# Four-layer Fourier tower on one core: the activations R stored in blocks of 8 channels by 4 neighbouring x instead of 16 channels by 2

## The edit

`R` goes from (half, 32, 16, 2) to (half, 32, 8, 4): a 32x32 block holds 8 channel positions by 4 neighbouring x where it held 16 by 2, and a half is now a half of the channels where it was one image of the pair. Relus 0 and 1 write the first half and relus 2 and 3 the second, in pieces of four elements instead of two. The first transpose waits for two relus of its pair and the second for four. In `RT` the operand that `grow` reads lies in runs of 32 elements instead of 64; the number of matmuls and of columns stays. The tables that describe the layout of `G` (`gx_part`, `pick_out`, `same`, `rep`), the x gather at the end and the weights of `grow` follow it; the set-up has one more matmul and eight smaller products in place of four, and the table `cs` is 120 columns (61 KB) wider.

```diff
--- before.py
+++ after.py
@@ -24,7 +24,7 @@
 
 LAYOUT = [("ident", 128), ("row_inv", 64), ("col_inv", 64), ("x_col", 64), ("x_row", 224),
           ("col_fwd", 32), ("row_fwd", 96), ("w1_re", 2), ("w1_im", 2), ("sign", 1),
-          ("gx_part", 4), ("gy_row", 32), ("same", 16), ("rep", 128), ("pick_out", 128),
+          ("gx_part", 4), ("gy_row", 32), ("same", 8), ("rep", 256), ("pick_out", 128),
           ("gmodes", PM), ("quarter", 4), ("of_pair", BP),
           ("cos_q", 64), ("sin_q", 64), ("cos_k", 64), ("sin_k", 64), ("causal", 64), ("rank", 6), ("own", 16)]
 AT = {}
@@ -87,19 +87,19 @@
 
     xt, xv, yh, x0 = p // 32, p // 16 % 2, p // 8 % 2, p // 4 % 2
     xr = np.arange(4)
-    xg = 32 * (xr // 2) + 2 * (xr % 2) + (8 * xt + 4 * xv + x0)[:, None]
+    xg = 16 * xr + (4 * xt + 2 * xv + x0)[:, None]
     f["gx_part"][:] = grid[xg]
     f["gy_row"][:] = grid[32 * yh[:, None] + np.arange(32)]
 
-    k_yh, k_x0 = p // 32 % 2, p % 2
-    e = np.zeros((128, 2, 2, 2, 2))
-    for v in range(2):
-        e[p, v, v, k_yh, k_x0] = 1
-    f["same"][:] = e.reshape(128, 16)
-    r = np.zeros((C, 2, 2, 2, OG, 2))
+    k_yh, k_x1, k_x0 = p // 32 % 2, p // 2 % 2, p % 2
+    e = np.zeros((128, 2, 2, 2))
+    e[p, k_x1, k_yh, k_x0] = 1
+    f["same"][:] = e.reshape(128, 8)
+    r = np.zeros((C, 2, 2, 2, 2, 4, 4))
     for ch in range(C):
-        r[ch, ch % 2, :, ch // 2 % 2, ch // 4, :] = 1
-    f["rep"][:C] = r.reshape(C, 128)
+        h, og = ch // 2 % 2, ch // 4
+        r[ch, h, ch % 2, :, og // 4, og % 4, :] = 1
+    f["rep"][:C] = r.reshape(C, 256)
 
     fields = np.stack([np.tile(grid[:, None], (1, S)), np.tile(grid[None], (S, 1)), np.ones((S, S))])
     m = np.fft.fft2(fields.astype(np.float64))[:, kx][:, :, ky] / S
@@ -114,7 +114,7 @@
 
     g = np.zeros((128, 2, 2, 32))
     for xl in range(2):
-        g[p, yh, xl, 8 * xt + 4 * xv + 2 * xl + x0] = 1
+        g[p, yh, xl, 16 * xl + 4 * xt + 2 * xv + x0] = 1
     f["pick_out"][:] = g.reshape(128, 128)
     half = HR // 2
     theta = (1.0 / (np.float32(10000.0) ** (np.arange(half, dtype=np.float32) / np.float32(half)))).astype(np.float32)
@@ -181,8 +181,8 @@
         Zs = sb("Zs", K6, 2, 32)
         Zt = sb("Zt", C, 32)
         V = sb("V", 2, 512)
-        R = sb("R", 2, 32, 16, 2)
-        RT = sb("RT", 2, 2, 4, 2, 64)
+        R = sb("R", 2, 32, 8, 4)
+        RT = sb("RT", 2, 2, 4, 4, 32)
         US = sb("US", 2, 512)
         U = sb("U", 2 * NKY, C)
         XT = sb("XT", PM)
@@ -240,7 +240,7 @@
 
         def r_part(g):
 
-            return R[:].rearrange("p i g w x -> p w (i g) x")[:, 4 * g:4 * g + 4]
+            return R[:, g // 2].rearrange("p a w x -> p w a x")[:, 4 * (g % 2):4 * (g % 2) + 4]
 
         def zt_part(kyp):
 
@@ -257,7 +257,7 @@
 
         block = ctx.enter_context(nc.Block())
 
-        xg = x.rearrange("b (h t l z) (u y) o -> u z h l t b (y o)", h=2, t=8, l=2, u=2)
+        xg = x.rearrange("b (h l t z) (u y) o -> u z h l t b (y o)", h=2, l=2, t=8, u=2)
 
 
         Zf = Z[:].rearrange("p a b c d -> p (a b c d)")
@@ -363,7 +363,8 @@
                 a = mm(ps[0:32, 0, 4 * l:4 * l + 4], W("w2n")[0:32, 32 * l:32 * l + 32], W("q1T")[0:32, :], start=True, stop=True)
             a.then_inc(setup_pe, 1)
             pe.wait_ge(setup_dve, 1)
-            mm(ps[:, 1, 0:16], K("rep")[0:32, :], q1w2, start=True, stop=True)
+            for v in range(2):
+                mm(ps[:, 1, 16 * v:16 * v + 16], K("rep")[0:32, 128 * v:128 * v + 128], q1w2, start=True, stop=True)
 
             mm(ps[:, 2, 0:8], XT[0:32, 0:128], W("comps")[0:32, :], start=True, stop=True).then_inc(setup_pe, 1)
 
@@ -491,7 +492,7 @@
                 for v in range(2):
                     for xt in range(4):
                         a = mm(ps[32 * xt:32 * xt + 32, 5, 0:256], qs[:, v].rearrange("p a b -> p (a b)"),
-                               RT[:, :, :, xt, v, :], start=(v == 0), stop=(v == 1))
+                               RT[:, v, :, :, xt, :].rearrange("p i a y -> p (i a) y"), start=(v == 0), stop=(v == 1))
                 a.then_inc(pe_g, 1)
 
             def modes_w2(n):
@@ -723,7 +724,7 @@
                 act.wait_ge(pe_b, n + 1)
                 act.wait_ge(rt_ready, 2 * n)
                 for g in range(4):
-                    act.activation(r_part(g), ps[:, g, :].rearrange("p (w a x) -> p w a x", w=4, x=2), ACT.Relu).then_inc(r_ready, 1)
+                    act.activation(r_part(g), ps[:, g, :].rearrange("p (w a x) -> p w a x", w=4, x=4), ACT.Relu).then_inc(r_ready, 1)
 
             def us_copy(n):
                 act.wait_ge(pe_c, n + 1)
@@ -857,8 +858,9 @@
             cp(q1w2, ps[0:32, 0, 0:16]).then_inc(setup_dve, 1)
             ve.wait_ge(setup_pe, 2)
             for l in range(L):
-                tt(qs_all[:, l].rearrange("p v m q -> p (v m) q"), ps[:, 1, 4 * l:4 * l + 4].unsqueeze(1).to_broadcast([128, 16, 4]),
-                   K("same").unsqueeze(2).to_broadcast([128, 16, 4]), ALU.mult)
+                for v in range(2):
+                    tt(qs_all[:, l, v], ps[:, 1, 16 * v + 4 * l:16 * v + 4 * l + 4].unsqueeze(1).to_broadcast([128, 8, 4]),
+                       K("same").unsqueeze(2).to_broadcast([128, 8, 4]), ALU.mult)
             ve.wait_ge(T["w_ps"], 1)
             ve.wait_ge(wr_zero, 1)
             for i in range(2):
@@ -910,8 +912,8 @@
                 tt(dst, src, bz[:, bass.ds(l, 1)].rearrange("p a k c s -> p c (a k) s"), ALU.add).then_inc(zt_dve, 1)
 
             def turn_r(n, i):
+                ve.wait_ge(r_ready, 4 * n + 2 * i + 2)
                 if i == 0:
-                    ve.wait_ge(r_ready, 4 * n + 4)
                     ve.wait_ge(pe_g, n)
                 ve.transpose(RT[:, i].rearrange("p a b c d -> p (a b c d)"), R[:, i].rearrange("p a b c -> p (a b c)")).then_inc(rt_ready, 1)
```

## The computation

```python
h = conv1x1(concat([x, grid_x, grid_y]), p_w, p_b)          # (64, 32, 64, 64)
for i in range(4):
    x_ft = rfft2(h)                                         # only 24 x 12 modes are used
    y = irfft2(einsum("bixy,ioxy->boxy", x_ft, fw[i]))
    r = relu(conv1x1(y, w1_w[i], w1_b[i]))
    h = h + conv1x1(r, w2_w[i], w2_b[i])
h = conv1x1(relu(conv1x1(h, q1_w, q1_b)), q2_w, q2_b)       # (64, 64, 64)
# then attention + layer norm, mixture of experts + layer norm
```

## Baseline

| | |
|---|---|
| median of 3 runs | 1397.96 us (1395.6 to 1402.02) |
| the profiled execution | 1395.55 us, its span 1393.7 us |
| PE busy, mean granted clock | 1216.8 us (87% of the span), 0.951 |
| DVE busy | 821.4 us (59%) |
| ACT busy | 763.3 us (55%) |
| POOL busy | 194.8 us (14%) |
| chain that ended last, by engine | PE 73%, issue 9%, ACT 6%, POOL 4%, DVE 4% |
| load of the constant table `cs` | 825.5 KB, 7.7 us from issue to landing |

### Its profile

One profiled execution on the slowest core, in us unless ns is written; L12 is line 12 of the kernel. 1 busy time (PEld: TensorE's weight loads), 2 busy tenths in 40 slices (PEclk: granted clock), 3 DMA queues, 4 the chain that ended last, 5 costly groups with the idle time before them and its releaser, 6 DMA issues.

```text
span 1393.7 us, 86599 instructions
## 1 busy us (share of the span) xinstructions
PE 1216.8 (87%) x39118; PEld 768.4 (55%) x39118; DVE 821.4 (59%) x1386; ACT 763.3 (55%) x1424; POOL 194.8 (14%) x245
## 2 busy tenths in 40 slices
PE   3879999997699999986999999958999999587896
PEld 2645666665456666645566565545666656244353
DVE  4636666665356666652566666635666666437398
ACT  3346666664366666643666666625666666213343
POOL 0001111110001111100011111000000103940000
PEclk9989999999899999996999999989999999887798
DMA  5020000000300000003000000016100000000000
GB/s 204 29 112 0 0 0 0 0 0 3 139 0 0 0 0 0 0 2 139 1 0 0 0 0 0 0 27 85 15 0 0 0 0 6 7 1 1 0 8 23
DMA packets 41880, 27.99 MB, mean 20 GB/s; under 512 B 39896, under 2 KB 41048, under 8 KB 41304
## 3 DMA queue, kind: packets, MB, share of 16 engines
q1 hardware_dynamic: 41816, 26.99, 6.6%
HBM read 25.93 MB, written 1.05 MB: 19 GB/s over the span
## 4 chain that ended last, share of the span: by engine, by line
PE 73%; issue 9%; ACT 6%; POOL 4%; DVE 4%; DVEq 0%; POOLq 0%
PE ps L439 11%; PE ps L426 10%; PE ps L451 10%; PE ps L462 9%; PE ps L493 9%; PE ps L483 8%; ACT V L720 6%; PE ps L506 4%; PE ps L524 3%; PE ps L666 2%; PE ps L660 2%; PE ps L685 2%; POOL G L1227 1%; POOL fws L1222 1%; POOL G L1225 1%
## 5 line engine op out<-in xcount | busy, mean ns | idle before, releaser
L726 ACT ACTIVATE R<-ps 128x512 f32<-128x512 f32 x512 | 269.9, 618 | 140.5 <-PE ps L451 140.5
L916 DVE STREAM_TRANSPOSE RT<-R 128x1024 f32<-128x1024 f32 x256 | 317.1, 1240 | 0.0
L1178 POOL COPY Zs<-Z 128x288 f32 (+1 forms) x128 | 95.0, 742 | 917.6 <-PE ps L426 857.1
L930 DVE TENSOR_TENSOR G<-G,ps 128x256 f32 (+1 forms) x128 | 53.9, 421 | 244.6 <-PE ps L493 244.6
L451 PE MATMUL ps<-V,cs 24*64 24x512 f32 x2048 | 145.9, 622 | 36.1 <-ACT V L720 36.1
L731 ACT COPY US<-ps 128x512 f32<-128x512 f32 x256 | 137.6, 589 | 70.9 <-PE ps L462 70.9
L720 ACT COPY V<-ps 128x512 f32<-128x512 f32 x256 | 137.4, 589 | 70.5 <-PE ps L439 70.5
L426 PE MATMUL ps<-w1c,Zs 64*32 64x64 f32 x12288 | 155.3, 228 | 15.2 <-issue 8.4
L439 PE MATMUL ps<-cs,Zt 64*64 64x64 f32 x8192 | 154.5, 225 | 14.8 <-issue 11.2
L439 PEld LDWEIGHTS ps<-cs,Zt 64*64 64x64 f32 x8192 | 136.2, 138 | 49.6 <-issue 49.6
L936 DVE TENSOR_TENSOR H<-H,ps 128x144 f32 (+1 forms) x256 | 109.1, 476 | 73.3 <-PE ps L506 73.3
(11 more groups left out here) (180 smaller groups left out, 1047.2 us busy)
## 6 DMA issues: line engine op xcount, KB each, us to landing
fws<-in_fw SPq DMA_DIRECT2D x4, 4608.0 KB, 14.6
fws<-in_x SPq DMA_DIRECT2D x64, 64.0 KB
out<-fws SPq DMA_DIRECT2D x16, 64.0 KB, 2.1
cs<-in_const SPq DMA_DIRECT2D x1, 825.5 KB, 7.7
sm<-in_small SPq DMA_DIRECT2D x1, 435.0 KB, 5.5
fws<-in_ew SPq DMA_DIRECT2D x12, 16.0 KB, 2.0
R<-in_ew SPq DMA_DIRECT2D x1, 192.0 KB, 2.9
pbd<-in_pT SPq DMA_DIRECT2D x4, 0.4 KB
```

Source lines behind the costliest of these rows:

```text
L726: act.activation(r_part(g), ps[:, g, :].rearrange("p (w a x) -> p w a x", w=4, x=2), ACT.Relu).then_inc(r_ready, 1)
L916: ve.transpose(RT[:, i].rearrange("p a b c d -> p (a b c d)"), R[:, i].rearrange("p a b c -> p (a b c)")).then_inc(rt_ready, 1)
```

## Expected

PE was taken to set the pace in the layers. A gain of -1.0 to 0 us and set-up costs of +0.5 to +1.2 us were to vanish in the spread, giving 1398 us, range 1391 to 1404.

## Timing with the edit

Run time stayed within half a per cent, up by 0.48%.

The change made the kernel slower by 0.48%: 1405.53 us against 1399.42 us for the kernel before in the same comparison (medians of 20 runs each), a ratio of 1.0048 with a 95% interval of 1.0035 to 1.0060. The profiled execution after has a span of 1401.5 us, 7.8 us more than the one before; single executions of either kernel spread over some 10 us, so a share of that difference is chance, and the medians decide. The kernel before was 1.5 us slower in these 20 runs than in the three that were known ahead (1397.96 us).

A forecast was written before the change was run, and what follows sets the result against it.

The forecast's parts named there:

- the removed dependence: First transpose's wait on relus 2 and 3: its removal gains at most 1.0 us, since DVE's own order still gates it.
- the new layout: On PE, cols_fwd reading pieces of four and grow reading runs of 32: should cost or give little, no difference showing.
- the set-up adds 0.5 to 1.2 us: Set-up ahead of the layers, on the path: added products and wider table together cost +0.5 to +1.2 us.
- The table: Constants loaded in the set-up: 61 KB more on 825.5 KB that lands in 7.7 us adds some 0.6 us.
- the eight products: Set-up products: four take 0.61 us, so eight of half the size add at most 0.6 us.
- the sum itself: Whole kernel: -1.0 to 0 us and +0.5 to +1.2 us, nothing to be seen beside runs spreading over 6 us.
- a move of the gaps: Layer starts: longer program moves issue gaps; one more of 3.00 us per layer gives 12 us, 1410 us; slower by over 0.5%: 0.08.

## Review

### Why the prediction was wrong

The prediction was 1398 us with a range of 1391 to 1404, and within 0.5% of the kernel before at 0.82. The kernel took 1405.53 us, 0.48% (0.35% to 0.60%) more than the 1399.42 us of the kernel before. Of the 7.5 us between forecast and result, 1.5 are the kernel before itself, which was forecast from three runs; the other 6 are the change.

The main cause of the measured outcome, as far as the runs show it, is the place of PE's program against the packets of 256 instructions in which code is loaded, not what the change computes. One more matmul in the set-up moves all later PE instructions by four, and with them the points in the first step of each layer, the first pass of the loop over pairs, where PE stops for code. With that move alone, and nothing added on the path, the kernel before became slower by 0.36% (0.17% to 0.55%); moved by 128 instructions it became faster by 0.36% (0.23% to 0.49%); moved by 256, so that the gaps fall at the same instructions again, it took the same time (0.9996, 0.9978 to 1.0014). The changed kernel moved by 128 took 0.9971 (0.9957 to 0.9985) of the time of before. One run speaks against the place as the whole cause: the changed kernel moved by 256 had its gaps at the instructions of before and still took 1.0045 (1.0024 to 1.0066).

What it rested on, point by point:

- That the removed dependence is worth nothing was right. The first transpose had a second gate, the copy of XT ahead of it on DVE, and the change left that. It started 2.15 us after the first relu before and 2.10 us after, and 27 steady steps took 210.13 us before and 210.07 after.
- That the new layout costs PE nothing was right. The matmuls that read the relu's output took 143.5 us for 143.6 and those that read the transposed one 137.1 for 137.5. With layout, waits and the wider table alone the kernel took 1.0002 of the time (0.9984 to 1.0020).
- That the set-up adds 0.5 to 1.2 us was right in its size, 1.1 us, and in part by luck. The table was put at 0.6 us and the constants landed 0.8 later; the eight products were put at up to 0.6 and cost nothing on the path; the extra matmul, which the sum left out, cost 0.4.
- The step that failed is the sum itself. It counted instructions and waits that the change adds or removes, took the gaps at issue as fixed, and had no term for the granted clock. The prediction did name a move of the gaps as the strongest way to a slower kernel, with one more 3.00 us gap in each layer and 1410 us, but gave a loss of over 0.5% a chance of 0.08. The gaps did move, but no gap of that kind was added: all gaps of PE at issue took 51.5 us for 50.3. In the profile of the second layer a gap of 1.67 us after the first of eight transposes became one of 1.87 us ahead of all eight, and then the granted clock fell to 0.50 (1.2 GHz) for about 3.4 us, as it did in three of the four layers. The eight transposes then took 1.94 us, and the 16 matmuls behind them 1.84 us for 1.11. The first steps of the four layers took 48.0 us for 41.9.

The Trainium skill says on its page "Runtime: NRT & Kernel Launch", in "Instruction fetch mechanics", that code comes in blocks of 16 KiB, 256 instructions, and that the cost of crossing a border is "mostly hidden". The block size agrees with the traces here: 58 packets make 0.95 MB, and moving PE's program by 256 instructions brought the gaps back to the same instructions. The cost does not agree where a layer begins: PE stood still for 0.7 to 2.4 us at such points in the first steps of the layers, in the kernel before and in the changed one.

That the clock is a link rests on two things. The first is the profiles. In three profiles with the program at the changed place (the change, and the kernel before with one more matmul on the path or off it) the gap at the transposes had a mean of 2.22 us, and the clock was lowered in 8 of 12 first steps, for 2.2 us a step on average. In six with it at the place of the kernel before the gap was 1.94 us, and the clock was lowered in 8 of 24, for 0.78 us. The four first steps took 47.7 us a run against 44.4 on average. These 3.3 us don't show in the whole spans, which have a mean of 1399.7 us in both groups: nine single executions are too few for that.

The second is the mean granted clock of every timed execution. It was 0.945 on average with the change (20 executions), 0.945 with the kernel before moved by four instructions, and 0.948 to 0.949 with the kernel before. It was also 0.945 with the changed kernel moved by 256, the run that stayed slow, and 0.949 with the kernel before moved by 256, which didn't. A clock lower by 0.0043 is some 12 us more at 0.50; if each cost what it cost the matmuls above (1.84 us for 1.11), that is 5 us. This is an estimate from above, since half the clock costs nothing where PE waits anyway. The gain of the move by 128 is of another kind: the clock of the kernel before moved in this way is 0.949 as well. In its profile PE's gaps over 0.35 us in the four first steps sum up to 4.4 us for 10.4 and these steps take 38.1 us for 41.9, but the turns between the layers take 132.1 us for 127.7, and where the 5 us come from in the whole isn't shown.

Two things stay open. What decides whether the clock falls wasn't settled: with the layout alone it stayed at 1.00 after a gap of 1.67 us in two layers and fell after one of the same 1.67 us in a third. And the whole change moved by a full packet should have come back to some 1.0015, the set-up and its later constants included, but took 1.0045. Leaving out the second set-up matmul, with the eight products kept, gave 1.0023 (1.0001 to 1.0044). With the gaps at the instructions of before the clock falls in some executions and not in others, and the change may shift how often; four more instructions ahead of the loop on DVE alone did not (0.9988), and the eight products were not tried in the kernel before.

### What to carry to other kernels

Where a loop is preceded by a long straight program, a change of one matmul in the set-up can move the time by some tenths of a per cent through the points at which code is loaded. Before a layout or a wait is blamed for such a difference, compare the steady steps of the two traces, and time the old kernel with as many idle instructions added where its engine waits anyway. Look also at the mean granted clock of many executions, not only at one profile. Gaps that the profile puts down to "issue", with code packets beside them, belong in the range of a prediction, on both sides. A dependence is only worth what the next gate behind it leaves, and the engine's own order is such a gate.

### What the runs showed of the hardware that was not expected

Moving PE's program with useless matmuls, done in a wait at the start, changed the time of the same computation from 1.0036 (4 instructions) through 0.9996 (256) to 0.9964 (128), some 10 us of 1400. Gaps of some 2 us of PE in the first step of a layer were followed by up to 3.4 us at a granted clock of 0.50 in some layers and not in others, so that such a gap can cost more than its own length: the 16 matmuls of `cols_inv` then took 1.84 us in place of 1.11.
